# Shared statistics for the first norms, an earlier rotation-table load and a re-planned order in an eight-core attention and expert kernel

**Profiler page.** How to read it: one execution, slowest core, us unless ns; L and a number is a source line. 1 busy time by engine, 2 the same in 40 slices (tenths; PEclk the granted TensorE clock), 3 DMA queues, 4 the chain that set the end, 5 groups by cost and what they waited for, 6 DMA issues and landing times. The chain is left out here.

```text
span 577.9 us, 15518 instructions; the slowest of 8 cores (571.5 to 577.9 us)
## 1 busy us (share of the span) xinstructions
PE 491.4 (85%) x5812; PEld 267.1 (46%) x5812; DVE 444.9 (77%) x1194; ACT 391.2 (68%) x688; POOL 184.2 (32%) x429
## 2 busy tenths in 40 slices
PE   1446888899999998999899989999999668998987
PEld 0233344353454444535345445444354444555887
DVE  6727898979987968997997898999974658973531
ACT  1221673678789687868788789777689535668873
POOL 0153331606344354443452363514227400020000
PEclk9856697999999999899999999999999986999998
DMA  7497503001340312220160052221000221100000
GB/s 174 122 217 196 139 3 89 2 2 38 103 102 2 99 44 54 86 70 1 38 188 17 3 139 56 78 58 39 2 3 1 82 61 45 28 3 3 1 6 5
DMA packets 33086, 34.68 MB, mean 60 GB/s; under 512 B 8125, under 2 KB 27366, under 8 KB 32598
## 3 DMA queue, kind: packets, MB, share of 16 engines
q1 hardware_dynamic: 33014, 33.71, 22.5%
HBM read 23.20 MB, written 10.29 MB: 58 GB/s over the span
## 5 line engine op out<-in xcount | busy, mean ns | idle before, releaser
L1367 DVE TENSOR_REDUCE top<-banks 128x1 f32<-128x512 f32 (+2 forms) x496 | 284.2, 627 | 23.2 <-PE banks L1342 15.7
L1454 ACT ACTIVATE probs<-banks 128x512 f32<-128x512 f32 (+4 forms) x403 | 249.9, 684 | 74.3 <-PE banks L1423 43.6
L1482 PE MATMUL bank_pv<-probs,values 128*18 128x256 f32 (+2 forms) x2304 | 148.8, 353 | 2.3 <-POOL probs L1461 1.9
L1461 POOL TENSOR_SCALAR_AFFINE_SELECT probs<-probs 128x512 f32<-128x512 f32 x96 | 60.8, 638 | 177.0 <-ACT probs L1454 176.8
L1335 PE MATMUL banks<-k_first,q_stack 56*128 56x512 f16 (+3 forms) x416 | 72.4, 367 | 12.2 <-DVE top L1367 6.8
L1423 PE MATMUL banks<-q_stack,k_first 58*128 58x256 f16 (+3 forms) x704 | 70.6, 277 | 11.7 <-DMA q_stack<-neg_top 5.0
L1482 PEld LDWEIGHTS bank_pv<-probs,values 128*18 128x18 f32 x2304 | 50.2, 97 | 48.2 <-issue 27.0
L1335 PEld LDWEIGHTS banks<-k_first,q_stack 56*128 56x128 f16 x416 | 19.6, 95 | 61.6 <-issue 24.9
L1423 PEld LDWEIGHTS banks<-q_stack,k_first 58*128 58x128 f16 x704 | 25.8, 95 | 47.1 <-ACT probs L1454 15.0
L1164 POOL TENSOR_TENSOR split_q<-work,split_q 128x256 f16<-128x256 f32 (+2 forms) x20 | 15.7, 784 | 68.3 <-ACT split_q L1127 68.2
L1342 PE MATMUL banks<-ident,mask_b 64*128 64x64 bf16 (+1 forms) x576 | 36.4, 204 | 0.0
(11 more groups left out here) (158 smaller groups left out, 694.8 us busy)
## 6 DMA issues: line engine op xcount, KB each, us to landing
we<-in_we SPq DMA_DIRECT2D x9, 512.0 KB, 3.6
q_scratch<-split_q SPq DMA_DIRECT2D x11, 256.0 KB, 2.7
q_stack<-q_scratch SPq DMA_DIRECT2D x12, 224.0 KB
k_scratch<-split_k SPq DMA_DIRECT2D x8, 256.0 KB, 2.8
w<-in_wd SPq DMA_DIRECT2D x8, 256.0 KB, 5.3
k_scratch<-split_k SPq DMA_DIRECT2D x16, 128.0 KB, 2.0
q_stack<-q_scratch SPq DMA_DIRECT2D x4, 448.0 KB
k_first<-k_scratch SPq DMA_DIRECT2D x6, 256.0 KB
```

The costliest lines, as they stand in the source:

```text
L1367: nc.vector.reduce_max(dst[:, half * HM + heads[0]:half * HM + heads[0] + len(heads), qt], bank_of("max", q, i)[:, 0:len(heads) * n].rearr ...
L1454: last = nc.scalar.activation(dst, src, ACT.Exp, scale=exp_scale)
L1461: nc.gpsimd.affine_select(out=tile, in_=tile, compare_op=ALU.is_ge, fill=0.0, base=0, pattern=[[0, G], [1, P]], channel_multiplier=-1).the ...
L1482: last = nc.tensor.matmul(bank_pv[r % len(bank_pv)][32 * g:32 * g + 2 * V_COLS, first + lo:first + hi], values[:, par, x, s // 2 * G + g, ...
```

**Starting point.**

| | before |
|---|---|
| median of three runs | 579.07 us |
| the profiled execution's own time | 579.78 us |
| span of its slowest core | 577.9 us (the cores: 571.5 to 577.9) |
| TensorE matmul busy | 491.4 us (85%) |
| VectorE busy | 444.9 us (77%) |
| ScalarE busy | 391.2 us (68%) |
| GpSimd busy | 184.2 us (32%) |
| mean granted TensorE clock, slowest core | 0.936 |

**Task.**

```python
def _layernorm(x, axis=-1, eps=1e-05):
    m = jnp.mean(x, axis=axis, keepdims=True)
    v = jnp.var(x, axis=axis, keepdims=True)
    return (x - m) / jnp.sqrt(v + eps)
...
    h = x                                   # x is _layernorm(input) here
    for l in range(N_LAYER):                # 4 layers, 16 heads of 8
        xn = _ln(h, ln1_w[l], ln1_b[l])     # eps 1e-06
        a = _attn(xn, Wq[l], bq[l], Wk[l], bk[l], Wv[l], bv[l], Wo[l], bo[l], u_bias[l])
        h = h + a
        fn = _ln(h, ln2_w[l], ln2_b[l])
        ff = jax.nn.gelu(fn @ W1[l].T + b1[l], approximate=False) @ W2[l].T + b2[l]
        h = h + ff
...
    x = x + _L0_attn_ref(_layernorm(x, axis=-1), ...)
    x = x + _L0_ffn_ref(_layernorm(x, axis=-1), ...)
```

**Patch.** For blocks 1 and 2 of the first layer, one set of statistics of the raw input now gives both norms. VectorE computes it with both variances and the first guess of both roots; GpSimd makes the three Newton steps, centres the block for the first layer straight from the raw input, and afterwards normalises the input in place. The separate `stats` stages of these two blocks are gone. The rest of the rotation table depends, in the plan, on the tables alone and no longer on the second load of block 0. Two estimates of DMA lags and load sizes are altered. When the planner has chosen a score stage and its start, it now takes neighbour banks (which let one ScalarE instruction exponentiate both halves) only if they are free by then, without a second allowance of 100 ns. All offsets of the planner are replaced, and TensorE's slack goes from 300 to 200, so the orders of all engines change. The diff is cut to its core.

```diff
+def shares_norm(a):
+
+    return 0 < a < NB
...
-SLACK = {"pe": 300, "act": 200, "dve": 300, "pool": 300, "sp": 300}
...
-SOONER = {("act", "a"): 20084, ("act", "b2"): 988, ("act", "copy"): -7718, ("act", "d"): -554,
...
+SLACK = {"pe": 200, "act": 200, "dve": 300, "pool": 300, "sp": 300}
...
+SOONER = {("act", "a"): -22607, ("act", "b2"): 3564, ("act", "exp"): 40239, ("act", "gates"): 9162,
...
-            return 30 if other.name[0] in TRANSFERS and other.name[0] != "load" and self.name[0] != "shift" \
-                else LANDING.get(self.name[0], 1500)
+            in_turn = other.name[0] in TRANSFERS and (self.name[0], other.name[0]) not in (("store", "load"), ("shift", "shift"))
+            return 30 if in_turn else LANDING.get(self.name[0], 1500)
...
-            add("dve", ("x", b), n * 720 + 2000, ("sp", ("table",)), ("dve", ("x", 1) if b == 2 else ("x_centre",)))
+            add("dve", ("x", b), n * 410 + 540, ("sp", ("table",)))
+            add("pool", ("x_centre", b), n * 800, ("pool", ("a", b, "centre")))
     for name, n in ((("rot",), 1), (("wd", 0), 5), (("late",), 9), (("wa", 1), 2), (("wd", 1), 5)):
-        add("sp", name, n * ISSUE, ("sp", ("load", 0, 1)))
+        add("sp", name, n * ISSUE, ("sp", ("table",) if name == ("rot",) else ("load", 0, 1)))
...
-        return (slots + keys) * (1.42 if name[0] == "load" else 1.1) / (1 + (name[0] == "load" and in_haste(name[1])))
+        return (slots + keys) * (1.42 if name[0] == "load" else 1.1) \
+            * ((HH - HM if name[2] else HM) / HH if name[0] == "load" and in_haste(name[1]) else 1)
...
-    if k:
+    if k and not shares_norm(k):
         add("dve", ("a", k, "stats"), n * 410 + 360 + 1500 * a_short(k),
-            *[("dve", ("d", j, "down")) for j in steps_before(k)], l == 0 and ("dve", ("x", NB - 1)),
-            (a_centred_by(before), ("a", before, "centre")))
+            *[("dve", ("d", j, "down")) for j in steps_before(k)], (a_centred_by(before), ("a", before, "centre")))
...
-        add("pool", ("a", k, "newton"), NEWTON * 4 * 280, ("dve", ("a", k, "stats")))
+        add("pool", ("a", k, "newton"), NEWTON * 4 * 280, ("dve", ("x", k) if shares_norm(k) else ("a", k, "stats")))
...
-        k == 0 and ("dve", ("x_centre",)),
+        ("dve", ("x_centre",)) if k == 0 else k < NB and ("pool", ("x_centre", k)),
...
-    def banks_for(stage, at):
+    def banks_for(stage, at, wait=APART):
...
-            if max(map(freed_at, side)) <= max([at, *map(freed_at, free)]) + APART:
+            if max(map(freed_at, side)) <= max([at, *map(freed_at, free)]) + wait:
...
-            stage.at = banks_for(stage, at)
+            stage.at = banks_for(stage, at, 0)
...
+        x_stat = sb("x_stat", [P, NB, 2, 6])
+        x_moments = sb("x_moments", [P, NB, 2, 2])
+        x_root = sb("x_root", [P, NB, 3, 4])
...
-            eng.wait_ge(ln_a, A_LN[k] + ln_ops(len(tiles), a_short(k)))
+            if shares_norm(k):
+                eng.wait_ge(ln_shared[k], shared_ops(k))
+            else:
+                eng.wait_ge(ln_a, A_LN[k] + ln_ops(len(tiles), a_short(k)))
             if k > 0:
 
                 wait_product(eng, "a", k - 1, "turn")
             for i, t in enumerate(tiles):
-                last = centre(ops, a_centred[:, i, :], h[:, t, :], a_moments, a_root, i)
+                if shares_norm(k):
+                    last = centre(ops, a_centred[:, i, :], h[:, t, :], x_moments[:, k], x_root[:, k], len(tiles) + i, i)
+                else:
+                    last = centre(ops, a_centred[:, i, :], h[:, t, :], a_moments, a_root, i)
...
+                elif k < NB:
+                    pool.wait_ge(ln_shared[k], shared_ops(k) + 1)
...
+            if name == "newton" and shares_norm(k):
+                newton_steps(pool, nc.gpsimd, ln_shared[k], 1 - 2 * n, 2 * n, x_root[:, k])
+            elif name == "newton":
+                newton_steps(pool, nc.gpsimd, ln_a, A_LN[k], n, a_root)
...
+        def both_roots(chain, root, var, n):
+            nc.vector.tensor_scalar(root[:, 0, 0:n], var, EPS_OUT, None, ALU.add).then_inc(chain, 1)
+            nc.vector.tensor_scalar(root[:, 0, n:2 * n], var, 1 + EPS_LAYER, EPS_OUT * EPS_LAYER, ALU.mult, ALU.add)\
+              .then_inc(chain, 1)
+
+        def first_guess(chain, root, n):
+
+            nc.vector.tensor_scalar(root[:, 1, 0:2 * n].bitcast(I32), root[:, 0, 0:2 * n].bitcast(I32), -0.5,
+                                    float(0x5f3759df), ALU.mult, ALU.add).then_inc(chain, 1)
+
+        def shared_statistics(dve, chain, tiles, stat, moments, root):
+
+            n = len(tiles)
+            for i, t in enumerate(tiles):
+                nc.vector.bn_stats(stat[:, i, :], h[:, t, :]).then_inc(chain, 1)
+            dve.wait_ge(chain, n)
             for i in range(n):
-                nc.vector.bn_stats(a_stat[:, i, :], h[:, i, :]).then_inc(ln_x, 1)
-            dve.wait_ge(ln_x, n)
+                nc.vector.bn_aggr(moments[:, i, :], stat[:, i, :]).then_inc(chain, 1)
+            dve.wait_ge(chain, 2 * n)
+            both_roots(chain, root, moments[:, 0:n, 1], n)
+            dve.wait_ge(chain, 2 * n + 2)
+            first_guess(chain, root, n)
+
+        def shared_ops(b):
+
+            return 2 * BLOCKS_OF[0][b][1] + 3 + 4 * NEWTON
+
+        def shared_centre(pool, b):
+
+            t0, n = BLOCKS_OF[0][b]
+            pool.wait_ge(ln_shared[b], shared_ops(b))
+            pool.wait_ge(a_normed, b + 1)
             for i in range(n):
-                nc.vector.bn_aggr(a_moments[:, i, :], a_stat[:, i, :]).then_inc(ln_x, 1)
-            dve.wait_ge(ln_x, 2 * n)
-            nc.vector.tensor_scalar(root[:, 0, 0:n], var, EPS_OUT, None, ALU.add).then_inc(ln_x, 1)
-            nc.vector.tensor_scalar(root[:, 0, n:2 * n], var, 1 + EPS_LAYER, EPS_OUT * EPS_LAYER, ALU.mult, ALU.add)\
-              .then_inc(ln_x, 1)
-            dve.wait_ge(ln_x, 2 * n + 2)
-            nc.vector.tensor_scalar(root[:, 1, 0:2 * n].bitcast(I32), root[:, 0, 0:2 * n].bitcast(I32), -0.5,
-                                    float(0x5f3759df), ALU.mult, ALU.add).then_inc(ln_x, 1)
-            short_newton_steps(dve, ln_x, 1 - 2 * n, 2 * n, root)
+                last = centre(nc.gpsimd, h[:, t0 + i, :], h[:, t0 + i, :], x_moments[:, b], x_root[:, b], i)
+            last.then_inc(ln_shared[b], 1)
...
+            if b:
+                shared_statistics(dve, ln_shared[b], range(t0, t0 + n), x_stat[:, b], x_moments[:, b], x_root[:, b])
                 return
-            base = LN_FIRST + BLOCKS_OF[0][0][1] + sum(ln_ops(m, True) + m for _, m in BLOCKS_OF[0][1:b])
-            statistics(dve, ln_x, base, list(range(t0, t0 + n)), a_stat, a_moments, a_root, EPS_OUT)
-            short_newton_steps(dve, ln_x, base, n, a_root)
-            base += ln_ops(n, True)
-            dve.wait_ge(ln_x, base)
-            for i in range(n):
-                centre(nc.vector, h[:, t0 + i, :], h[:, t0 + i, :], a_moments, a_root, i).then_inc(ln_x, 1)
-            dve.wait_ge(ln_x, base + n)
+            shared_statistics(dve, ln_x, range(n), a_stat, a_moments, a_root)
+            short_newton_steps(dve, ln_x, 1 - 2 * n, 2 * n, a_root)
```

More of the change, by code:

```diff
@@ L271 @@
 TRANSFERS = ("first", "table", "rot", "late", "wa", "wd", "we", "store", "load", "shift")
-SLACK = {"pe": 300, "act": 200, "dve": 300, "pool": 300, "sp": 300}
-SOONER = {("act", "a"): 20084, ("act", "b2"): 988, ("act", "copy"): -7718, ("act", "d"): -554,
[L277 to L280, removed]
[3 rows of a table removed]
[L284 to L287, removed]
+SLACK = {"pe": 200, "act": 200, "dve": 300, "pool": 300, "sp": 300}
+SOONER = {("act", "a"): -22607, ("act", "b2"): 3564, ("act", "exp"): 40239, ("act", "gates"): 9162,
+          ("act", "gelu"): -26207, ("act", "high"): -27855, ("act", "score"): -26047, ("act", "up"): 4634,
+          ("dve", "a"): 17379, ("dve", "d"): -97572, ("dve", "down"): 10326, ("dve", "low"): 3547,
+          ("dve", "max"): 5133, ("dve", "router"): 1508, ("dve", "top"): 12036, ("dve", "x"): -3674,
[3 rows of a table added]
+          ("pool", "d"): 6654, ("pool", "low"): 25292, ("pool", "mask"): 29719, ("pool", "x_centre"): -11993,
+          ("sp", "first"): 4156, ("sp", "load"): -5718, ("sp", "out"): 5697, ("sp", "rot"): 1015,
+          ("sp", "shift"): 2746, ("sp", "store"): -21870, ("sp", "table"): 1194, ("sp", "wa"): 2567,
+          ("sp", "wd"): -3357}
 class Stage:
@@ L700 @@
     A_LN[_k] = _n
-    _n += ln_ops(len(block_tiles(_k)), a_short(_k))
+    _n += ln_ops(len(block_tiles(_k)), a_short(_k)) * (not shares_norm(_k))
 for _k in range(STEPS):
@@ L823, in build @@
         ln_x, ln_a, ln_d = sem("ln_x"), sem("ln_a"), sem("ln_d")
+        ln_shared = [sem(f"ln_shared{b}") for b in range(NB)]
         summed, bounded, scaled = sem("summed"), sem("bounded"), sem("scaled")
@@ L903, in build @@
         LN_FIRST = 2 * BLOCKS_OF[0][0][1] + 3 + 3 * NEWTON
```

(45 more changed lines are left out.)

**After the run.** Run time went down by 3.0%.

The kernel after takes 562.38 us (median of four runs, 560.69 to 562.78) against 579.18 us before: a ratio of 0.9702, 95% interval 0.9676 to 0.9729, 16.8 us less. That is three times the 5 us that were forecast and outside the range of 567 to 580.5 us.

A forecast was written before the change was run, and what follows sets the result against it. Getting block 0 to its first scores was taken to hold the kernel before about 60 us: of 10.3 us of VectorE waits about 6.4 could go, 6 sooner, 5 kept; 579.1 less 5 is 574 us, range 567 to 580.5.

The forecast's parts named there:

- the 5 us that were forecast: Whole kernel: 5 us of the 6 us gained before the first score kept, 579.1 to 574 us; faster by over 0.3%: 0.72.
- What bounds the start: Before about 60 us: VectorE's waits for rotation table (6.16 us) and block 1's split (4.17 us); about 6.4 us can go.
- The 6 us before the first score: Start of the kernel: maxima follow one another from about 38 us, and the first score product comes 6 us sooner.
- GpSimd's longer chain: Before the first score: GpSimd's added work takes back some of the about 6.4 us; no size given.
- Whether it is kept: Behind the first score: TensorE runs almost gapless, so 5 of the 6 us are kept.
- the new order in the middle: Middle of the kernel: the changed order may cost or gain a little; no size given.
- The way to slower: Handover into own tiles and experts: 5 us more idle, 3 us for split exponentials, 582 us; slower by over 0.3%: 0.16.

**Why the prediction was wrong, and what gave the 17 us.**

The main cause of the 16.8 us is the new order of instructions on all engines: about 11 us arise behind the first 128 value products, where only the order (with its PSUM banks) differs. The other 6 us arise before them. (A value product is TensorE's product of exponentiated scores with the values; there are 2304 of them, in one fixed order, so they mark equal amounts of work in every kernel.) On the slowest cores the two parts are 11.2 and 5.8 us. The prediction had the small part and took the large one for noise.

**What bounds the start.** It said that the second half of the rotation table and GpSimd's work on block 1 keep VectorE from the first maxima, and that about 6 us can go before the first score. The place was right. With the rest of the table issued behind block 0's loads again, and nothing else changed, VectorE waited 15.55 us for it and the kernel took 571.18 instead of 562.38 us. In the shipped order the earlier table is thus worth 8.8 us, more than the wait of 6.16 us in the kernel before suggests, because the new order places the rotations of both later blocks ahead of all maxima and so leans on it. The new order with the whole old head (norms, table load and order up to the first scores as before) took 574.46 us, 3.3 us more than with the late table; this difference holds the shared norms and the rest of the new head together, and the norms were not run apart.

**The 6 us before the first score.** The first score product moved from 58.24 to 52.09 us, and up to value product 128 the median core went from 81.0 to 74.6 us. That the number fits is in part luck. The first shift, without which no score can start, was ready at 55.85 us before:

```profile
55.57 0.28 DVE L1393 SCALAR_TENSOR_TENSOR neg_top<-neg_top,banks 16x128 f16<-16x128 f16 x1
```

In the kernel after it was ready at 44.23 us, and over the eight cores the median went from 54.7 to 43.7. So the maxima gained 11 us and not 6. The prediction let them start at 38.08 us, with the first row-maximum product, as if the stacks landed then; but TensorE had no idle time before that product, which stood right behind block 1's projections, and after the change it came at 34.53 us. The new order then spends about 4 us of the 11: from the shift being ready to the first score it was 2.4 us before and 6.3 us after (medians), because TensorE now does seven pairs of row-maximum products between the two and not four. Nor did GpSimd's longer chain take time back: block 1 was turned at 25.75 instead of 32.95 us.

**Whether it is kept.** It said that TensorE runs almost gapless behind and 5 of the 6 us are kept. The keeping was right, for a given order: with the table late again the median core started its tail 9.7 us later and needed 483.2 us for it, where the kernel after needs 482.8. "Almost gapless" was not: TensorE was idle for a tenth of the tail before the change.

**The new order.** It said that the new order in the middle "may cost or gain a little", and its sum has no term for it. This is the step that failed. Behind value product 128 the old order took 494.9 us and the new one 482.8 us (medians; the cores lie at 491.1 to 495.3 and at 480.3 to 485.6), and that difference belongs to the order: kernels that combined the old order with the new head had 493.3 and 491.6 us there, kernels that combined the new order with the whole old head, or with the new head and the table late, 482.6 and 483.2 us. The diff replaced every offset of the planner, and offsets and slack alone can move the time by more than the whole change: with the new program planned by the old ones the kernel took 582.18 us, slower than before (ratio 1.0049), although it reached its first value product 4.9 us sooner. The tail's rows before the change have 49.8 us of TensorE idle time behind product 128 on the slowest core; the room was there, and the term for it should have been wide and not zero.

**How the tail became shorter.** TensorE's idle time in it fell from 49.8 to 42.4 us in the median core, and on every core (48.6 to 50.1 us before, 42.2 to 44.8 after). The lower clock (1.2 GHz) has a smaller part: its time in the tail fell from 31.5 to 24.4 us in the median, but the cores overlap (20.5 to 34.1 and 20.9 to 32.2 us). Two cores with nearly the same time at the lower clock, 22.3 us before and 20.9 after, all of it behind product 1536, still needed 491.4 and 482.4 us for the tail. What the clock adds is seen between products 128 and 512: before, one core without a stretch at the lower clock took 89.8 us and the five cores with 6.8 us of it took about 92.3; after, all eight took 81.5 us and none had one. On the slowest core before, that stretch follows thin work:

```profile
90.00:95.00 5.00, 3.19 (x38) 1.78 (x39) 4.93 (x12) 1.31 (x2) 0.07 (x1) 0.98 0.75 226
95.00:100.00 5.00, 4.77 (x28) 2.66 (x28) 3.29 (x7) 2.02 (x3) 0.00 (x0) 0.50 0.02 3
```

TensorE worked for only 3.19 us from 90 to 95 us (it waited 1.34 us for a shift at 93.78), and the granted clock was 0.50 from 95 to 100; on the slowest core after, it never left 1.00 from 65 to 150 us. Fewer split exponentials are not the cause through ScalarE's time: 403 became 380, but ScalarE's busy time in them only went from 249.9 to 249.1 us. With the old bank choice put back (neighbour banks allowed 100 ns later) the kernel took 565.54 us, so the mended choice is part of the tail's gain with about 3 us, through the order that the planner builds with it. Which moves in the order give the other 8 us was not separated, and the two altered estimates of DMA lags and load sizes were not tried alone.

**Why the halves did not add.** The new head with the old order behind it took 575.58 us, a ratio of 0.9922 to before; the old head with the new order took 574.46 us, 0.9921. The product of both is 0.984, and the kernel after is at 0.970. The missing 8 us lie between the start and value product 128. With the new head and the old order behind it TensorE waited 9.9 us for the shifts of the first two quads. With SyncE's old order as well, the first shift was ready at 43.78 us and sent at 51.62, behind the last late constant and block 1's store, and TensorE waited 8.92 us for it. In the kernel after, SyncE sent it at 45.80 us and issued the late constants behind it. The Trainium skill, page "DMA: Bandwidth & Descriptors", section "Anatomy of one DMA — SWDGE (gpsimd) path", says that any semaphore wait happens on the issuing sequencer before dispatch. A wait in the kernel before agrees: SyncE issued nothing from 10.65 to 19.97 us while it waited 9.3 us for block 0's split queries; in the 7.8 us above it waited for nothing and was busy issuing. The other way round, the new order's longer way from the first shift to the first score costs its 4 us with the old head too, where nothing pays for it.

**The way to slower.** A spoiled handover to the own tiles did not come: the thin stretch before the last layer moved from 460 to 500 us to 420 to 460 us (28.41 us busy of 40 at a clock of 0.83, where it was 29.61 at 0.79). Fixed windows cut it at different places; from value product 1536 to the end the median core went from 195.1 to 193.4 us. Nor were there more split exponentials, for which that case had 3 us, but 23 fewer.

**What to carry to other kernels.**

When a change re-plans the order of everything, the order is a change of its own and can be larger than what the diff is named for: price it from the idle time that the rows show in the whole span, with a wide term on both sides, and not as zero. Cut two traces at the same units of work, not at the same times; then a gain falls apart into a head that is handed on one to one and a tail that belongs to the order. Look at where a forecast gain arises even when its size comes out: here 11 us gained and 4 us spent looked like the forecast 6. To test one half, pin the order of every engine, the one that issues transfers included, and expect the junction to cost something.

**What the runs showed of the hardware.**

The tail is very reproducible: two kernels with the same order whose first 128 value products ended 8.8 us apart, on different cores in different executions, needed 81.49 and 81.51 us, 208.00 and 207.95 us, 194.72 and 194.65 us for the three stretches of work behind them (value products 128 to 512, 512 to 1536, and 1536 to the end).

The issue of one and the same transfer on SyncE can take very different times. In the kernel with the new head and SyncE's old order, the last of the late constants, 128 KB, held SyncE for 3.03 us, where the one before it took 0.38:

```profile
42.76 0.38 SPq L2450 DMA_DIRECT2D be<-in_be  x1
43.18 3.03 SPq L2450 DMA_DIRECT2D x_own<-in_x_own  x1
```

In the kernel with the rotation table late the same transfer took 0.62 us to issue (at 60.27 us). The DMA share was high in both cases (0.97 from 43 to 46 us, 0.98 from 60 to 61 us), so a full set of DMA engines alone does not explain the 3 us; what does stays open. A plan that counts on one issue time for it can be off by 2 to 3 us.
